# A fused graph-attention and mixture-of-experts kernel: the last counted level of expert tiles closed five token tiles into its group, and the token groups placed every 10 slots instead of 11

## Chip, cores and metric

One core of one Trainium2 chip. The metric is the device time of one execution, in microseconds. A change is called faster or slower when the median of several runs moves against the kernel before; the runs of the kernel before lie between 631.03 and 632.58 us.

## What is computed

```python
x = x + gnn(layernorm(x), edges, weight, attn_l, attn_r)        # 6250 rows of 256
...
x = x + ffn(layernorm(x), gate_w, gate_b, W1, b1, W2, b2)
...
# ffn, for n rows:
probs = softmax(xf @ gate_w + gate_b)                           # 8 experts
top2_vals, top2_idx = top_k(probs, 2)
out = sum over experts e of  cw[:, e] * (gelu(xf @ W1[e] + b1[e]) @ W2[e] + b2[e])
```

The reference computes every expert on every row and weights by zero where an expert is not among the row's two. The kernel sorts the (row, expert) pairs by expert, computes each pair once and adds the two results of a row at the end.

## The kernel before

Rows are handled in 49 **token tiles** of 128 rows, seven tiles to a **group** (groups 0 to 6). A first stage (until about 120 us) transforms all rows and writes tables to HBM. After it everything runs on one axis of **slots**, a loop that each engine walks in the same order (`for s in range(-2, ...)`), waiting for the others by semaphores.

In every slot TensorE serves **expert tiles**: 105 tiles of 128 dispatched rows, each of one expert. In slot s, TensorE does the second product of the tile that is three slots old, transposes the tile loaded from `dispatched_rows` (`turn_x`, L1292; tile q is turned in slot q + 2 from tile 7 on), transposes the gelu output, and does the first product of the tile turned a slot before. VectorE forms the low halves of the float32 splits (`x_low`, L1228; `h_low`, L1235), ScalarE the high halves, the gelu and the store to `expert_rows` (L778).

Between the pieces of the expert tiles, ScalarE and VectorE work on token groups, at slots that tables fix relative to `BASES[g]`:

- `front(g)` on VectorE, at offsets 0 to 4. It begins (L1003) with a wait for the group's gathers by GpSimd (L593 and L596, 14 indirect DMAs, two for each token tile), and ends with the graph layer's output.
- ScalarE's squares at offsets 5 and 6; `back(g)` on VectorE at offsets 7 to 18: gate logits, top two, and at offset 10 `posi` (L1137), the row in `dispatched_rows` of each pair. The ranks behind it are small matmuls of TensorE (`ranks(g)`, L1358 to L1364).
- GpSimd, strictly in this order: scatters of group g (L605, 14 indirect DMAs, behind `posi` of g), gathers of group g + 2, scatters of group g + 1, and so on.
- At offset 17, TensorE transposes a one-hot table (L1373), which waits for the tile list `ti` (L957) that VectorE makes at offset 16.

**Levels.** Before all rows are dispatched, some expert tiles are already full: after k token tiles at least 2k - 7 of them. `READY` lists for each counted group where the next **level** begins; the tiles of a level may be read once the groups it counts are scattered. With `FULL = (0, 1, 2, 3, 4)` the last level holds tiles 63 to 104 and waits for all groups, their scatters, and for eight padding DMAs that SyncE issues (`pads`, L445) just ahead of the level's first load (L459).

**Combine.** `complete(k)` is the number of expert tiles that must be stored before the two expert rows of token tile k's rows can be read. GpSimd then gathers them (L619, two indirect DMAs for each token tile, 98 in all, in the order of k), VectorE adds them (L1243, L1245), SyncE stores `out`. `complete` is 77 for token tiles 0 to 34, 91 for 35 to 41, and 105 for the last seven. VectorE's place for combine k is `COMB[k]`: eight slots behind the tile that it needs, then one every 0.72 slot.

Of the kernel before, what the change touches and what calls it, by code (L numbers as in the profile page):

```python
# [10 lines left out]
ALU = mybir.AluOpType  # L11
# [4 lines left out]
P = 128  # L16
TOP = 2
GT = 7
# [11 lines left out]
CR = 7  # L30
SIZES = (7, 7, 7, 7, 7, 7, 7)
FULL = (0, 1, 2, 3, 4)
EARLY_BIAS = 50

BUBBLES = {1: 4}
# [1 line left out]

BASES = {3: 13, 4: 24, 5: 35, 6: 46}  # L40
FRONT = ((0, 2, 1), (1, 1, 0), (2, 2, 1), (3, 2, 2), (4, 2, 1))
BACK = ((7, 1, 1), (8, 2, 1), (9, 1, 0), (10, 0, 1), (12, 0, 1), (16, 1, 1), (18, 1, 0))
EXPS = ((1, 0, 1),)
# [2 lines left out]
RANKS, ONE_HOT = 10, 17  # L46
FIRST_FRONT = {1: ((4, 0, 4), (5, 0, 10)), 2: ()}
FIRST_BACK = {1: (), 2: ((10, 2, 1), (11, 1, 0), (12, 0, 1), (14, 1, 1), (15, 1, 0), (18, 1, 0)),
              6: ((53, 1, 1), (54, 2, 1), (55, 1, 0), (56, 0, 1), (57, 1, 1), (58, 1, 0), (60, 1, 0))}
FIRST_EXPS = {1: ((4, 0, 1),), 2: ((7, 0, 1),)}  # L50
FIRST_SQUARES = {1: ((6, 0, 7),), 2: ((8, 0, 7),)}
FIRST_NORMS = {1: ((7, 0, 7),), 2: ((10, 2, 2), (11, 2, 1))}
FIRST_RANKS = {1: (8, 9), 2: (12, 18), 6: (56, 59)}

STARVED = {7: ((2, 0, 4), (1, 1, 6)), 8: ((1, 1, 4), (2, 0, 5), (1, 1, 1), (2, 0, 5), (2, 1, 2))}
LAST_EXP, WEIGHTS = 12, 16
# [28 lines left out]
def gnn_moe(nc, n, x, edges, gw, attn_l, attn_r, gate_w, gate_b, w1, b1, w2, b2, out):  # L85
    D = x.shape[1]
    H, DH = attn_l.shape
    E = gate_w.shape[1]
# [4 lines left out]
    NT = NP // P  # L93
    SEVENS = NT // GT
    GROUPS = len(SIZES)
    LAST = GROUPS - 1
    START = [sum(SIZES[:g]) for g in range(GROUPS + 1)]
    GROUP = [g for g in range(GROUPS) for _ in range(SIZES[g])]
# [6 lines left out]
    TILES, DUMMIES = pieces(n, E)  # L105
# [9 lines left out]
    assert DUMMIES <= GT and WIDTH == HC * D and CAP % P == 0 and P == 2 * DH and KC == 2 and H == 4 and E == 8  # L115


    READY = [2 * START[g + 1] - (E - 1) for g in FULL]
    FROM = FULL[-1]
    CEILS = GROUPS - FROM  # L120
    NF = len(FULL)
    LEVELS = NF + 1

    def level(q):
        return sum(q >= r for r in READY)

    def complete(k):

        return min(TILES, 2 * START[max(FROM, GROUP[k]) + 1] + E - 1)

# [42 lines left out]
    with ExitStack() as ctx:  # L175
        def sb(name, shape, dt=F32):
            return ctx.enter_context(nc.sbuf_tensor(name, shape, dt))
# [4 lines left out]
        bank = [ctx.enter_context(nc.psum_tensor(f"bank{i}", [P, 512], F32)) for i in range(8)]  # L182
# [7 lines left out]
        ones = sb("ones", [P, P], BF16)  # L190
# [31 lines left out]
        both16 = sb("both16", [P, GT, E], BF16)  # L222
        rank = sb("rank", [P, GT, E])
        posf = sb("posf", [P, GT, TOP])
        posi = sb("posi", [P, NT, TOP], I32)
        filled = sb("filled", [P, GROUPS + 1, E])
        filled_i = sb("filled_i", [1, E], I32)
        tnow = sb("tnow", [P, (CEILS + 1) * E])
        tdown = sb("tdown", [P, CEILS * E])
# [20 lines left out]
        with ExitStack() as early:  # L250
# [50 lines left out]
        s_dummies, s_lev, s_fill, s_pads, s_em, s_gexp, s_oht, s_oh = (  # L301
            sem(k) for k in ("s_dummies", "s_lev", "s_fill", "s_pads", "s_em", "s_gexp", "s_oht", "s_oh"))
# [26 lines left out]

        rank_bank = bank[7][:, 0:GT * E]  # L330
        count_bank = bank[7][:, GT * E:GT * E + E]
        oh_bank = bank[7][:, 512 - P:512]
        square_bank = bank[7][:, P - 32:P - 32 + D]
        assert GT * E + E <= P - 32

        def seven_rows(dram, g):
            return dram[g * (GT * P):(g + 1) * (GT * P), :].rearrange("(p t) c -> p t c", p=P)
# [25 lines left out]
        def planned(s, where, first, steady):  # L363

            before, after = [], []
            for g in range(1, GROUPS):
                for at, b, a in first[g] if g in first else ((BASES[g] + o, b, a) for o, b, a in steady):
                    if at == s:
# [4 lines left out]
        def ranks_slot(g):  # L373
            return FIRST_RANKS[g] if g in FIRST_RANKS else (BASES[g] + RANKS, BASES[g] + ONE_HOT)

# [10 lines left out]
        def _(sp):  # L386
# [60 lines left out]
            def load_tile(j):  # L447
                lev = level(j)
                if j == 0 or level(j - 1) < lev:
                    until = START[FULL[lev] + 1] if lev < NF else NT  # L450
                    for k in range(START[FULL[lev - 1] + 1] if lev else 0, until):
                        sp.wait_ge(s_scat[SLOT[k]], 32 * use(k))
                    if lev == NF:
                        sp.wait_ge(s_pads, 16 * E)
                    sp.wait_ge(s_lev, lev + 1)
                if j >= XR:
                    sp.wait_ge(p_xT, j - XR + 1)
                r = sp.value_load(ti[j:j + 1, 0, lev:lev + 1], min_val=0, max_val=XS_ROWS - P)
                sp.dma_start(xin[:, j % XR, :], xs[ds(r, P), :]).then_inc(p_xin[j % XR], 16)  # L459
# [183 lines left out]
        def _(act):  # L643
# [145 lines left out]
            for s in range(-2, V[-1] + 5):  # L789
# [7 lines left out]
                for j in AT_S.get(s, ()):  # L797
                    if j < EARLY_BIAS:
                        y_out(j)
                for j in AT_STORE.get(s, ()):  # L800
                    store_tile(j)
                parts(s, 1)
                if s == BASES[LAST] + LAST_EXP:
                    act.wait_ge(s_em, 1)
# [4 lines left out]
        def _(dve):  # L809
            t = Steps(dve, s_steps)  # L810
# [19 lines left out]
            for c in range(KC):  # L830
                for ci in range(KC):
                    m = bank[7][:, (ci * KC + c) * W2:(ci * KC + c + 1) * W2]
# [66 lines left out]
            def full_tiles(g):  # L899
# [16 lines left out]
                t.wait()  # L916
                yield from places(1, FULL.index(g))

# [40 lines left out]
            def last_tiles():  # L959

                A = slice(0, CEILS * E)
                t.did(dve.tensor_scalar(tdown[:, A], filled[:, FROM + 1:GROUPS + 1, :].rearrange("p l e -> p (l e)"),
                                        1.0 / P, (P / 2 - 0.5) / P, ALU.mult, ALU.add))
                t.wait()
                t.did(dve.tensor_scalar(scr[:, A], tdown[:, A], MAGIC, -MAGIC, ALU.add, ALU.add))
                t.wait()
                t.did(dve.tensor_tensor(tnow[:, E:(CEILS + 1) * E].rearrange("p (l e) -> p l e", e=E),
                                        scr[:, A].rearrange("p (l e) -> p l e", e=E),
                                        tnow[:, 0:E].unsqueeze(1).to_broadcast([P, CEILS, E]), ALU.max))
                t.wait()  # L970
                t.did(dve.tensor_tensor(tnew[:, A], tnow[:, E:(CEILS + 1) * E], tnow[:, A], ALU.subtract))
                t.wait()
                t.did(dve.tensor_tensor_scan(uend[:, A], one_l[:, A], tnew[:, A], utotal[:, 0:1], ALU.mult, ALU.add))
                t.wait()
                t.did(dve.tensor_tensor(offs[:, A], tnow[:, E:(CEILS + 1) * E], uend[:, A], ALU.subtract))
                t.did(dve.tensor_tensor(ustart[:, A], uend[:, A], tnew[:, A], ALU.subtract))
                yield
                t.wait()
                yield from places(CEILS, NF)

            def one_hot(lev):

                dve.wait_ge(s_oht, lev + 1)
                at = slice(READY[lev - 1] if lev else 0, READY[lev] if lev < NF else TILES)
                dve.tensor_copy(oh[:, at], oh_bank[:, at]).then_inc(s_oh, 1)
# [86 lines left out]
            def back(g):  # L1072
                m, b0, x0 = SIZES[g], BASE[g], OWN[g]
# [42 lines left out]
                else:  # L1116
# [5 lines left out]
                dve.wait_ge(s_x2st[g % 2], 16 * sum(XN[g % 2:g + 1:2]))  # L1122
                dve.memset(gx[:, b0:b0 + m, D - 1:D], 1.0)
                t.did(dve.tensor_tensor(rank[:, N, :], rank_bank[:, 0:m * E].rearrange("p (t e) -> p t e", e=E),
                                        filled[:, g, :].unsqueeze(1).to_broadcast([P, m, E]), ALU.add))
                t.did(dve.tensor_tensor(filled[:, g + 1, :], count_bank, filled[:, g, :], ALU.add))
                t.wait()
                t.did(dve.tensor_tensor(mask[:, N, :, :], mask[:, N, :, :],
                                        rank[:, N, :].unsqueeze(2).to_broadcast([P, m, TOP, E]), ALU.mult))
# [9 lines left out]
                if g in FULL:  # L1139
                    yield from full_tiles(g)  # L1140
                if g == LAST:
                    dve.tensor_copy(filled_i[:, :], filled[0:1, GROUPS, :]).then_inc(s_fill, 1)
                    t.wait()
                    dve.sem_inc(s_em, 1)
                    yield from last_tiles()
# [102 lines left out]
            def add_bias2(j):  # L1248
                dve.wait_ge(p_y, j + 1)
                dve.wait_ge(p_yst[j % YR], 16 * (j // YR))  # L1250
                lev = level(j)
                if j == EARLY_BIAS:
                    dve.wait_ge(s_b2, 16)
# [15 lines left out]
            for s in range(-2, END):  # L1269
# [3 lines left out]
                for j in AT_S.get(s, ()):  # L1273
                    if j >= EARLY_BIAS:
                        add_bias2(j)
                if s in AT_H:
                    h_low(AT_H[s])
                parts(s, 1)
                if s == BASES[LAST] + WEIGHTS:
                    run(back_of[LAST], 1)  # L1280
# [8 lines left out]
        def _(pe):  # L1289
# [61 lines left out]
            def ranks(g):  # L1351
                pe.wait_ge(s_both, g + 1)
                if g:
                    pe.wait_ge(s_pos, g)
                    pe.wait_ge(s_oh, sum(f < g for f in FULL))
                n_g = SIZES[g]
                r = rank_bank[:, 0:n_g * E].rearrange("p (t e) -> p t e", e=E)
                pe.matmul(r, upper[:, :], both16[:, 0:n_g, :], start=True, stop=False)  # L1358
                for i in range(n_g - 1):
                    m = n_g - 1 - i  # L1360
                    pe.matmul(r[:, i + 1:n_g, :], ones[:, :], both16[:, i:i + 1, :].to_broadcast([P, m, E]),
                              start=False, stop=i == n_g - 2)
                for i in range(n_g):
                    ins = pe.matmul(count_bank, ones[:, :], both16[:, i, :], start=i == 0, stop=i == n_g - 1)  # L1364
                ins.then_inc(s_ranks, 1)
# [69 lines left out]
            def second_product(j, at):  # L1435
# [8 lines left out]
                if j == 0 or level(j - 1) < level(j):  # L1444
                    pe.wait_ge(s_oh, level(j) + 1)
                if j < EARLY_BIAS:
                    pe.matmul(o, oh[:, j:j + 1].to_broadcast([P, P]), br[:, HID:HID + D], start=False, stop=False)
# [63 lines left out]
```

## Time and profile before

| what | value |
|---|---|
| median of 3 runs | 631.19 us |
| lowest, highest | 631.03, 632.58 us |
| the profiled execution's own time | 632.16 us |
| its span | 630.4 us |
| TensorE busy | 485.6 us (77%) |
| VectorE busy | 362.8 us (58%) |
| ScalarE busy | 304.6 us (48%) |
| GpSimd busy | 311.6 us (49%) |
| mean granted TensorE clock | 0.891 |

The profile is one execution. Busy times are shares of the whole span and hide that its stages have different limits: the rows further down are therefore taken from single stages. In a row of the timeline the first number is the start in us from the span's start, the second the duration; a bracket gives the idle time before it and what ended it.

### The profile page before, as it was taken

What the parts mean: (1) busy time and instruction counts of PE and PEld (TensorE: products, weight loads), DVE (VectorE), ACT (ScalarE), POOL (GpSimd) and SP (SyncE); (2) the same over time, 40 slices, a digit from 0 to 9 for tenths busy, and PEclk for the clock granted to TensorE, in tenths of its full rate; (3) what the DMA queues carried; (4) which work ended last, traced back from release to release, by engine and by line L of the source; (5) the groups of instructions that cost most, each with busy time, mean ns of one, the idle gap of its engine ahead of it and who ended that gap; (6) DMA issues with size and microseconds to landing.
All of it is one profiled execution on the core that took longest, in us unless ns stands there. A gap on an engine that the chain in (4) does not pass through costs nothing.

```text
span 630.4 us, 13185 instructions
## 1 busy us (share of the span) xinstructions
PE 485.6 (77%) x3084; PEld 422.0 (67%) x3084; DVE 362.8 (58%) x1186; ACT 304.6 (48%) x680; POOL 311.6 (49%) x352
## 2 busy tenths in 40 slices
PE   5696899388220899989989999999999999993000
PEld 4564666268120688978979989899999999993000
DVE  1687559025682485784686757553444477775332
ACT  2473885245332666756658666644444444440000
POOL 6500008477247777476475621600000677777773
PEclk9797999879665799997999999999999999998555
DMA  7929697673416547456366452532224589988762
GB/s 259 356 84 299 203 281 217 213 241 89 147 50 213 154 159 246 131 179 205 118 198 195 147 177 89 195 122 69 85 68 127 150 254 281 272 262 271 207 199 86
DMA packets 84886, 114.97 MB, mean 182 GB/s; under 512 B 12940, under 2 KB 72788, under 8 KB 84688
## 3 DMA queue, kind: packets, MB, share of 16 engines
q1 hardware_dynamic: 49136, 54.98, 28.0%
q0 software_dynamic: 13440, 34.36, 18.4%
q10 hardware_dynamic: 22240, 24.80, 11.6%
q8 instruction: 32, 0.52, 0.4%
q14 instruction: 38, 0.31, 0.2%
HBM read 64.70 MB, written 49.47 MB: 181 GB/s over the span
## 4 chain that ended last, share of the span: by engine, by line
PE 53%; issue 12%; DVE 11%; POOL 9%; DMA 5%; ACT 5%; ACTq 2%; SPq 1%; POOLq 0%; DVEq 0%
PE bank L1418 6%; PE bank L1450 6%; PE bank L1443 6%; PE bank L1419 6%; PE bank L1442 6%; PE bank L1422 6%; PE bank L1431 6%; PE bank L1330 5%; PE bank L1292 4%; POOL dispatched_rows L605 4%; POOL gx L619 3%; DMA xr<-x,edge 2%; DVE gx L1043 2%; DMA xin<-dispatched_rows 1%; DVE gx L1064 1%
## 5 line engine op out<-in xcount | busy, mean ns | idle before, releaser
L619 POOL DMA_INDIRECT gx<-expert_rows,posi x98 | 100.5, 1026 | 112.3 <-DMA expert_rows<-yb 90.0
L605 POOL DMA_INDIRECT dispatched_rows<-gx,posi x98 | 103.9, 1060 | 92.6 <-DVE posi L1137 36.3
L1228 DVE TENSOR_TENSOR xTlo<-bank,xThi 128x256 fp32r<-128x256 f32 x105 | 44.4, 423 | 129.9 <-ACT xThi L749 128.1
L1442 PE MATMUL bank<-w2hi,hThi 128*128 x420 | 106.2, 285 | 0.2 <-ACT yb L764 0.2
L1443 PE MATMUL bank<-w2lo,hThi 128*128 x420 | 105.5, 284 | 0.0
L1418 PE MATMUL bank<-w1hi,xThi 128*128 x210 | 95.0, 452 | 2.2 <-issue 1.3
L758 ACT ACTIVATE hb<-bank 128x512 f32<-128x512 f32 x105 | 62.9, 599 | 57.3 <-PE bank L1422 56.3
L749 ACT ACTIVATE xThi<-bank 128x256 fp32r<-128x256 f32 x105 | 40.3, 384 | 102.8 <-PE bank L1292 102.0
L1419 PE MATMUL bank<-w1lo,xThi 128*128 x210 | 85.4, 406 | 0.0
L1442 PEld LDWEIGHTS bank<-w2hi,hThi 128*128 128x128 f32 x420 | 80.6, 192 | 4.9 <-issue 0.6
L1443 PEld LDWEIGHTS bank<-w2lo,hThi 128*128 128x128 f32 x420 | 80.6, 192 | 4.5
L1235 DVE TENSOR_TENSOR hTlo<-bank,hThi 128x512 fp32r<-128x512 f32 x105 | 71.8, 684 | 20.3 <-ACT hThi L770 19.6
L1330 PE MATMUL bank<-wcat,turned 128*128 128x309 f32 (+2 forms) x252 | 75.0, 420 | 5.7 <-ACT turned L667 5.6
L1450 PE MATMUL bank<-w2hi,hTlo 128*128 x420 | 68.9, 287 | 4.0 <-DVE hTlo L1235 4.0
L1292 PE MATMUL bank<-ident,xin 128*128 128x128 f32 x210 | 42.2, 284 | 36.3 <-DMA xin<-dispatched_rows 32.5
L1422 PE MATMUL bank<-w1hi,xTlo 128*128 x210 | 67.0, 401 | 0.0
L770 ACT ACTIVATE hThi<-bank 128x512 fp32r<-128x512 f32 x105 | 62.7, 598 | 7.6 <-PE bank L1431 3.8
L1431 PE MATMUL bank<-ident,hb 128*128 128x128 f32 x420 | 63.6, 274 | 1.4 <-ACT hb L758 1.4
L1450 PEld LDWEIGHTS bank<-w2hi,hTlo 128*128 128x128 f32 x420 | 58.6, 194 | 4.2 <-DVE hTlo L1235 4.2
L1330 PEld LDWEIGHTS bank<-wcat,turned 128*128 128x128 f32 x252 | 43.9, 199 | 17.3 <-ACT turned L667 8.8
L1292 PEld LDWEIGHTS bank<-ident,xin 128*128 128x128 f32 x210 | 26.0, 144 | 39.5 <-DMA xin<-dispatched_rows 24.8
L1431 PEld LDWEIGHTS bank<-ident,hb 128*128 128x128 f32 x420 | 49.9, 142 | 1.6 <-ACT hb L758 1.6
(206 smaller groups left out, 782.7 us busy)
## 6 DMA issues: line engine op xcount, KB each, us to landing
xin<-dispatched_rows SPq DMA_DIRECT2D x105, 128.0 KB
expert_rows<-yb ACTq DMA_DIRECT2D x105, 128.0 KB
xa<-x SPq DMA_DIRECT2D x7, 896.0 KB, 7.5
gnn_rows<-gx ACTq DMA_DIRECT2D x7, 896.0 KB, 5.1
xr<-gnn_rows SPq DMA_DIRECT2D x49, 128.0 KB, 3.3
out<-xr SPq DMA_DIRECT2D x49, 128.0 KB, 3.2
xr<-x ACTq DMA_DIRECT2D x5, 896.0 KB, 7.2
transformed_rows<-xt SPq DMA_DIRECT2D x7, 604.0 KB, 5.2
```

Of the source, the lines that this page charges most:

```text
L605: pool.indirect_dma_start(xs, bass.IndirectOffsetOnAxis(posi[:, k, i:i + 1], 0), gx[:, SLOT[k], 0:D], None, bounds_check=XS_ROWS - 1, oob_ ...
L619: pool.indirect_dma_start(gx[:, c + i * GT, 0:D].bitcast(I32), None, ys, bass.IndirectOffsetOnAxis(posi[:, k, i:i + 1], 0), bounds_check=X ...
L1235: dve.tensor_tensor(hTlo[:, j % 2, :], bank[3 + j % 2][:, :], hThi[:, j % 2, :].bitcast(F32), ALU.subtract).then_inc(p_hlo, 1)
L1292: ins = pe.transpose(to[:, c * P:(c + 1) * P], src[:, c * P:(c + 1) * P], ident[:, :])
L1330: ins = pe.matmul(row_bank(i)[:, 0:b - a], turned[:, i % RING, c * P:(c + 1) * P], wcat[:, c, a:b], start=c == 0, stop=c == KC - 1)
L1418: pe.matmul(o, lhs, weights(w1hi, at, c * HID, HID), start=c == 0, stop=False)
L1419: pe.matmul(o, lhs, weights(w1lo, at, c * HID, HID), start=False, stop=False)
L1422: ins = pe.matmul(o, xTlo[:, j % 2, c * P:(c + 1) * P], weights(w1hi, at, c * HID, HID), start=False, stop=c == KC - 1)
L1431: ins = pe.transpose(bank[3 + j % 2][:, c * P:(c + 1) * P], hb[:, j % 2, c * P:(c + 1) * P], ident[:, :])
L1442: pe.matmul(o, lhs, weights(w2hi, at, c * D, D), start=c == 0, stop=False)
L1443: pe.matmul(o, lhs, weights(w2lo, at, c * D, D), start=False, stop=False)
L1450: ins = pe.matmul(o, hTlo[:, j % 2, c * P:(c + 1) * P], weights(w2hi, at, c * D, D), start=False, stop=c == HC - 1)
```

## The change

The last counted level now closes five token tiles into group 4 (token tile 33) and no longer at the group's end: it counts 33 token tiles, so that level 5 begins at expert tile 2 * 33 - 7 = 59 and no longer at 63. `complete` falls from 77 to 73 for token tiles 0 to 32; the others keep theirs. For the count after five tiles TensorE makes five more small matmuls in group 4 and VectorE one more addition; the last level's tables have four rows of experts, not three. The bases of groups 4, 5 and 6 move from 24, 35, 46 to 23, 33, 43, with the places of group 6 that are written out moved by three slots.

```diff
+PART = 5
...
-BASES = {3: 13, 4: 24, 5: 35, 6: 46}
+BASES = {3: 13, 4: 23, 5: 33, 6: 43}
...
-              6: ((53, 1, 1), (54, 2, 1), (55, 1, 0), (56, 0, 1), (57, 1, 1), (58, 1, 0), (60, 1, 0))}
+              6: ((50, 1, 1), (51, 2, 1), (52, 1, 0), (53, 0, 1), (54, 1, 1), (55, 1, 0), (57, 1, 0))}
...
-FIRST_RANKS = {1: (8, 9), 2: (12, 18), 6: (56, 59)}
+FIRST_RANKS = {1: (8, 9), 2: (12, 18), 6: (53, 56)}
...
-    READY = [2 * START[g + 1] - (E - 1) for g in FULL]
     FROM = FULL[-1]
-    CEILS = GROUPS - FROM
+    PARTED = START[FROM] + PART
+    COUNTED = [START[g + 1] for g in FULL[:-1]] + [PARTED]
+    READY = [2 * k - (E - 1) for k in COUNTED]
+    CEILS = GROUPS - FROM + 1
...
-        return min(TILES, 2 * START[max(FROM, GROUP[k]) + 1] + E - 1)
+        return min(TILES, 2 * (PARTED if k < PARTED else START[GROUP[k] + 1]) + E - 1)
...
-                    until = START[FULL[lev] + 1] if lev < NF else NT
-                    for k in range(START[FULL[lev - 1] + 1] if lev else 0, until):
+                    for k in range(COUNTED[lev - 1] if lev else 0, COUNTED[lev] if lev < NF else NT):
...
-                t.did(dve.tensor_tensor(filled[:, g + 1, :], count_bank, filled[:, g, :], ALU.add))
+                if g == FROM:
+                    t.did(dve.tensor_tensor(filled[:, FROM + 1, :], part_bank, filled[:, g, :], ALU.add))
+                t.did(dve.tensor_tensor(filled[:, row(g + 1), :], count_bank, filled[:, row(g), :], ALU.add))
...
+                if g == FROM:
+                    for i in range(PART):
+                        pe.matmul(part_bank, ones[:, :], both16[:, i, :], start=i == 0, stop=i == PART - 1)
```

How the moved bases change an engine's order shows on VectorE in slot 23, where group 3's `posi` and group 4's `front` now meet. These are its rows before, from the slot's `x_low` on; `xTlo` is `x_low`, `hTlo` is `h_low`, and `ln<-gx` is the first instruction of `front(4)`, the one that waits for the gathers:

```order
L1228 TENSOR_TENSOR xTlo<-bank,xThi 128x256
L1235 TENSOR_TENSOR hTlo<-bank,hThi 128x512
L1123 MEMSET gx 128x7
L1124 TENSOR_TENSOR rank<-bank,filled 128x56
L1126 TENSOR_TENSOR filled<-bank,filled 128x8
L1128 TENSOR_TENSOR mask<-mask,rank 128x112
L1131 TENSOR_REDUCE posf<-mask 128x14
L1137 CAST posi<-posf 128x14
L1228 TENSOR_TENSOR xTlo<-bank,xThi 128x256
L1003 TENSOR_TENSOR ln<-gx 128x14
```

And these in the changed kernel, in the same slot (the lines have moved by 10 to 12):

```order
L1240 TENSOR_TENSOR xTlo<-bank,xThi 128x256
L1013 TENSOR_TENSOR ln<-gx 128x14
...
L1247 TENSOR_TENSOR hTlo<-bank,hThi 128x512
L1133 MEMSET gx 128x7
L1134 TENSOR_TENSOR rank<-bank,filled 128x56
L1138 TENSOR_TENSOR filled<-bank,filled 128x8
L1140 TENSOR_TENSOR mask<-mask,rank 128x112
L1143 TENSOR_REDUCE posf<-mask 128x14
L1149 CAST posi<-posf 128x14
```

The first ten instructions of `front(4)` now stand between `x_low` and `h_low`, ahead of `posi` of group 3. The same holds in slot 33 (`front(5)` ahead of `posi` of group 4) and slot 43 (`front(6)` ahead of `posi` of group 5).

On TensorE the ranks of group 4 (its slot is 33, before it was 34) read in the changed kernel:

```order
L1370 MATMUL bank<-both,upper 128x56
...
L1373 MATMUL bank<-both,ones 128x8
L1377 MATMUL bank<-both,ones 128x8 x5
L1379 MATMUL bank<-both,ones 128x8 x7
L1304 MATMUL bank<-ident,xin 128x128 x2
```

The row with x5 is the added count of the first five tiles; the row under it, the count of all seven, was there before.

## Rows read from the trace of the kernel before

**Rows 1.** The page, costliest groups: busy us, mean ns | idle before.

```profile
L619 POOL DMA_INDIRECT gx<-expert_rows,posi x98 | 100.5, 1026 | 112.3 <-DMA expert_rows<-yb 90.0
```

**Rows 2.** Timeline of POOL, first and last of the 98 combine gathers.

```profile
490.89 1.04 POOL L619 DMA_INDIRECT gx<-expert_rows,posi  x1 [82.71 <-DMA expert_rows<-yb]
...
619.99 0.99 POOL L619 DMA_INDIRECT gx<-expert_rows,posi  x1 [0.30 <-issue]
```

**Rows 3.** Timeline of ScalarE's queue: store of expert tile 76, stores of 103 and 104.

```profile
486.18 0.34 ACTq L778 DMA_DIRECT2D expert_rows<-yb  x1
...
576.15 1.39 ACTq L778 DMA_DIRECT2D expert_rows<-yb  x2
```

**Rows 4.** Windows: us, busy of each engine with counts, PEclk, DMA share, GB/s.

```profile
418.52:463.76 45.24, 45.24 (x314) 41.63 (x313) 18.80 (x39) 20.59 (x39) 0.00 (x0) 1.00 0.26 83
```

**Rows 5.** Timeline of PE: transposes of expert tiles 41, 43, 59, 63 and 72.

```profile
337.88 0.38 PE L1292 MATMUL bank<-ident,xin 128*128 128x128 f32 x2
...
345.39 0.42 PE L1292 MATMUL bank<-ident,xin 128*128 128x128 f32 x2
...
404.60 0.38 PE L1292 MATMUL bank<-ident,xin 128*128 128x128 f32 x2
...
418.52 0.38 PE L1292 MATMUL bank<-ident,xin 128*128 128x128 f32 x2
...
449.84 0.38 PE L1292 MATMUL bank<-ident,xin 128*128 128x128 f32 x2
```

**Rows 6.** Timeline of DVE, slots 23 and 24: group 3's posi, group 4's front.

```profile
257.56 0.42 DVE L1228 TENSOR_TENSOR xTlo<-bank,xThi 128x256 fp32r<-128x256 f32 x1 [0.83 <-ACT xThi L749]
258.05 0.69 DVE L1235 TENSOR_TENSOR hTlo<-bank,hThi 128x512 fp32r<-128x512 f32 x1
258.67 0.20 DVE L1124 TENSOR_TENSOR rank<-bank,filled 128x56 f32<-128x56 f32 x1
...
259.60 0.17 DVE L1137 CAST posi<-posf 128x14 int32<-128x14 f32 x1
...
261.23 0.17 DVE L1003 TENSOR_TENSOR ln<-gx 128x14 f32<-128x14 f32 x1
...
263.09 0.69 DVE L1235 TENSOR_TENSOR hTlo<-bank,hThi 128x512 fp32r<-128x512 f32 x1
...
264.99 0.42 DVE L1228 TENSOR_TENSOR xTlo<-bank,xThi 128x256 fp32r<-128x256 f32 x1
```

**Rows 7.** Timeline of POOL: group 3's first scatter, group 5's last gather.

```profile
260.61 1.02 POOL L605 DMA_INDIRECT dispatched_rows<-gx,posi  x1 [6.02 <-DVE posi L1137]
...
295.92 0.95 POOL L596 DMA_INDIRECT gx<-src_scores,edge  x1 [0.30 <-issue]
```

**Rows 8.** The chain that ended last: landing of group 3's last gather.

```profile
216.28 2.78 DMA gx<-src_scores,edge
```

**Rows 9.** Timeline of DVE: front of group 3 begins behind that landing.

```profile
219.18 0.18 DVE L1003 TENSOR_TENSOR ln<-gx 128x14 f32<-128x14 f32 x1 [1.02 <-DMA gx<-src_scores,edge]
```

**Rows 10.** Timeline of PE: the one-hot transposes of groups 3 and 4.

```profile
283.89 0.33 PE L1373 MATMUL bank<-ident,eqt 128*128 128x128 f32 x1 [2.05 <-DVE ti L957]
...
330.10 0.33 PE L1373 MATMUL bank<-ident,eqt 128*128 128x128 f32 x1 [2.42 <-DVE ti L957]
```

**Rows 11.** Windows behind those two waits, columns as in rows 4.

```profile
283.00:291.00 8.00, 6.50 (x27) 5.68 (x28) 1.88 (x11) 4.89 (x15) 5.87 (x8) 0.61 0.93 305
...
329.00:336.00 7.00, 5.70 (x37) 5.03 (x38) 2.88 (x16) 6.01 (x18) 5.17 (x7) 1.00 1.02 342
```

**Rows 12.** Timeline of SyncE's queue at the last level: load 62, pads, loads from 63.

```profile
402.28 0.33 SPq L459 DMA_DIRECT2D xin<-dispatched_rows  x1
403.37 8.91 SPq L445 DMA_DIRECT2D dispatched_rows<-xr  x8
414.79 5.19 SPq L459 DMA_DIRECT2D xin<-dispatched_rows  x5
```

**Rows 13.** Timeline of POOL: last scatter of group 6.

```profile
407.19 0.99 POOL L605 DMA_INDIRECT dispatched_rows<-gx,posi  x1 [0.30 <-issue]
```

More of the change, by code:

```diff
@@ L115, in gnn_moe, with row @@
     assert DUMMIES <= GT and WIDTH == HC * D and CAP % P == 0 and P == 2 * DH and KC == 2 and H == 4 and E == 8
-    READY = [2 * START[g + 1] - (E - 1) for g in FULL]
     FROM = FULL[-1]
-    CEILS = GROUPS - FROM
+    PARTED = START[FROM] + PART
+    COUNTED = [START[g + 1] for g in FULL[:-1]] + [PARTED]
+    READY = [2 * k - (E - 1) for k in COUNTED]
+    CEILS = GROUPS - FROM + 1
+    assert FULL == tuple(range(FROM + 1)) and 0 < PART < SIZES[FROM]
+    def row(g):
+        return g if g <= FROM else g + 1
     NF = len(FULL)
@@ L225, in gnn_moe @@
         posi = sb("posi", [P, NT, TOP], I32)
-        filled = sb("filled", [P, GROUPS + 1, E])
+        filled = sb("filled", [P, GROUPS + 2, E])
         filled_i = sb("filled_i", [1, E], I32)
@@ L331, in gnn_moe @@
         count_bank = bank[7][:, GT * E:GT * E + E]
+        part_bank = bank[7][:, GT * E + E:GT * E + 2 * E]
         oh_bank = bank[7][:, 512 - P:512]
         square_bank = bank[7][:, P - 32:P - 32 + D]
-        assert GT * E + E <= P - 32
+        assert GT * E + 2 * E <= P - 32
         def seven_rows(dram, g):
@@ L961, in last_tiles @@
                 A = slice(0, CEILS * E)
-                t.did(dve.tensor_scalar(tdown[:, A], filled[:, FROM + 1:GROUPS + 1, :].rearrange("p l e -> p (l e)"),
+                t.did(dve.tensor_scalar(tdown[:, A], filled[:, FROM + 1:GROUPS + 2, :].rearrange("p l e -> p (l e)"),
                                         1.0 / P, (P / 2 - 0.5) / P, ALU.mult, ALU.add))
@@ L1124, in back @@
                 t.did(dve.tensor_tensor(rank[:, N, :], rank_bank[:, 0:m * E].rearrange("p (t e) -> p t e", e=E),
-                                        filled[:, g, :].unsqueeze(1).to_broadcast([P, m, E]), ALU.add))
-                t.did(dve.tensor_tensor(filled[:, g + 1, :], count_bank, filled[:, g, :], ALU.add))
+                                        filled[:, row(g), :].unsqueeze(1).to_broadcast([P, m, E]), ALU.add))
+                if g == FROM:
+                    t.did(dve.tensor_tensor(filled[:, FROM + 1, :], part_bank, filled[:, g, :], ALU.add))
+                t.did(dve.tensor_tensor(filled[:, row(g + 1), :], count_bank, filled[:, row(g), :], ALU.add))
                 t.wait()
@@ L1141, in back @@
                 if g == LAST:
-                    dve.tensor_copy(filled_i[:, :], filled[0:1, GROUPS, :]).then_inc(s_fill, 1)
+                    dve.tensor_copy(filled_i[:, :], filled[0:1, GROUPS + 1, :]).then_inc(s_fill, 1)
                     t.wait()
```

## The prediction

> **What bounds the kernel now.** I read the end first. The costliest group of the page is GpSimd's gathers of the combine, 98 of them, with an idle time of 82.7 us ahead of the first that ended on a store of expert rows [rows 1, 2]. The timeline of GpSimd shows what follows: the first starts at 490.89, the last at 619.99, so 129.10 us for 97 steps, 1.331 us each, where one takes 1.0 and 0.3 lies between [rows 2]. That is an engine that never waits for long. The span ends at 630.4, some 10 us after the last gather, which is the landing, VectorE's two additions and the last store. So the end hangs on one thing: when the 98 gathers may start. They start when expert tile 76 is stored; its store is issued at 486.18 and the gather follows 4.71 us later [rows 2, 3].
>
> What sets that store is TensorE. From tile 63 (turned at 418.52) on it is busy without a gap at the full clock: 45.24 of 45.24 us for 13 tiles, 3.48 us each, at a granted clock of 1.00 [rows 4, 5]. Ahead of it lies the stretch with the token groups, in which GpSimd's scatters and gathers, VectorE's fronts and the expert tiles wait for each other. The reader is to see two chains: a line of tiles (TensorE) and a loop (GpSimd and VectorE), and that the change pulls on both.
>
> **The change, part by part.**
>
> *complete 77 to 73.* The first gather then waits for tile 72, four tiles earlier: 4 x 3.48 = **13.9 us less**, if the line of tiles stays where it is. Are the 98 gathers held up later? Token tiles 42 to 48 need all 105 tiles, that is, their 85th gather does. The store of tile 104 ends its issue at 577.5 [rows 3]; with the 4.71 us above it is usable at 582.3 less its 0.34 of issue, 581.9, which is 91.0 behind the first gather. With the start four tiles earlier against the line it is 104.9 behind. GpSimd gets to its 85th gather 84 x 1.331 = 111.8 us behind the first. That leaves 6.9 us, and a stall of the whole line moves both alike. Tiles 33 and 34 (need 77) and 35 to 41 (need 91) are reached with more to spare. So nothing of the 13.9 is given back there. VectorE's places of the combine move by the same four slots.
>
> *Counts.* Five matmuls of 128x8 on TensorE and one addition of 128x8 on VectorE. No matmul of 8 columns costs more than the 0.33 us of a 128-column transpose [rows 10], so 1.7 us is the upper bound and 0 the lower; they run overlapped and lie in slot 33, where TensorE will wait anyway (below). I take 0.
>
> *Groups every 10 slots.* Here is the cost. GpSimd's order is scatters of g, gathers of g + 2, and VectorE's `front(g + 2)` waits for these gathers. Before, `front(5)` stood 12 slots behind `posi` of group 3; now it is 10, and the same for group 4 and `front(6)`. The loop in time, from rows:
>
> - `posi` ends at 259.77, the first scatter starts at 260.61: 0.84 [rows 6, 7].
> - From there to the start of group 5's last gather, 14 scatters and 13 gathers later: 295.92 - 260.61 = 35.31, 28 issues back to back [rows 7].
> - From the start of a group's last gather to the front behind it: 219.18 - 216.28 = 2.90, of which the landing is 2.78 [rows 8, 9].
>
> That is 39.05 us, and ten slots of 3.5 to 3.6 us are 35 to 36. So **the loop, not the tiles, will set when `front(5)` and `front(6)` begin**. From the order of VectorE above, the two first parts of a front (261.23 to 263.09, 1.86 us) now also stand ahead of `posi`, then `h_low` (258.67 - 258.05 = 0.62), then `posi`'s part (258.67 to 259.77, 1.10): 3.58 us from the front's start to `posi` [rows 6]. On the clock of before, since nothing ahead of slot 23 moves:
>
> - `posi` of group 3: 259.77 + 1.86 = 261.6 (group 4's gathers have landed, its front does not wait).
> - `front(5)`, slot 33: 261.6 + 39.05 = 300.7. `posi` of group 4: 304.3.
> - `front(6)`, slot 43: 304.3 + 39.05 = 343.3.
>
> Slot 43 is where TensorE turns tile 41, at 337.88 [rows 5], and VectorE would reach its front about a microsecond later. It waits some 4.5 us, and has the slot's remaining work behind the wait: 1.86 + 1.10 and, from 263.09 to 264.99, 1.90 for `h_low` and the front's third part, 4.86 in all [rows 6]. So `x_low` of slot 44 (tile 42) starts at 348.2 and ends near 348.6. Queued behind it is TensorE's transpose of tile 43, which may not overwrite the bank: 348.7 instead of 345.39 [rows 5]. **The line of tiles is 3.3 us late.** It is so whether or not the waits at slots 30 and 33 change: a delay there is swallowed by the wait at 343.3. The one at slot 33 (tile 31) leaves its mark only on VectorE and TensorE between 300 and 343.
>
> *The clock.* A wait of TensorE can cost more than itself. After the wait of 2.05 us at 283.89 the granted clock over the next 8 us is 0.61, that is, half speed (1.2 GHz) for 6.2 of the 8 us, which loses 8 x 0.39 = 3.1 us; after the one of 2.42 us at 330.10 it stays at 1.00 [rows 10, 11]. One each way. The new wait is longer than both, so I take the drop: **another 3.1 us**, bounds 0 and 3.1.
>
> *The one-hot waits.* These two waits come of `ti` being late while ScalarE's squares of the next group hold up VectorE. The squares move one slot ahead of the one-hot of the group before, `ti` stays one slot ahead of it. I expect waits of about 2 us again; both lie ahead of 343.3 and are swallowed.
>
> *The last level at tile 59.* Its first load waits for all scatters and for the pads. Before, the pads run from 403.37 and load 63 follows at 414.79, 3.73 ahead of the transpose at 418.52, without a wait of TensorE [rows 5, 12]. The pads begin behind the load of the tile before (402.28), wherever that is, so that path shifts with the line, four tiles for four tiles. The scatters don't: group 6's `posi` is 8 slots ahead of the transpose of tile 59, and was 9 ahead of that of tile 63. The last scatter ended at 408.18; with 2.90 it was down at 411.1, 3.7 ahead of the load [rows 9, 12, 13]. One slot of 3.6 us eats that and leaves about 0. Cost 0, bound 1.
>
> **The sum.** 13.9 less, 3.3 more, 3.1 more: 7.5 us less, 632.16 - 7.5 = 624.7 for an execution like the profiled one. That one was 1.0 above the median of the runs, so **623.7 us** against 631.19. Without the clock's drop 620.6.
>
> The Trainium skill ("DMA: Bandwidth & Descriptors", section "Anatomy of one DMA — SWDGE (gpsimd) path") puts the fixed cost of a DMA from GpSimd at about 2.0 us, most of it the receipt of the last write. The trace has 2.78 for such a landing [rows 8]; by the page both turns of the loop would be 0.8 shorter and the time, as an estimate, 622.1. I go by the row.
>
> **The rivals.**
>
> - *The waits are absorbed.* VectorE has slack of a slot against TensorE, and the loop could run faster than in rows 7. For it: group 3's front waited 1.02 us [rows 9] and the kernel went on. Against: 39.05 is nearly all issue time of GpSimd, which nothing shortens. The whole 13.9 remains: 617.3.
> - *It costs more than once.* VectorE has 4.86 us of group work in slots of 3.5 us, three times. If it doesn't catch up before the squares and `back` of group 6, TensorE gets a second wait like those of rows 10 (2.0 to 2.4) and a second drop of the clock (3.1) behind tile 43: about 5 more, 628.8.
> - *Slower: the last level isn't ready.* If group 6's last scatter lands late, tile 59 waits for it. My estimate has it at about 411.1 - 10.8 + 3.3 = 403.6, with the load due at 404.60 + 3.3 - 3.73 = 404.2. Each microsecond over is one lost. If it isn't earlier than before, the transpose is at 418.5, the start of the combine where it was, and the idle time brings the clock down once more: 634.3. It turns into a loss from about 7.5 us of lateness on, less the clock. Against it: the places of group 6 are relative to slots, so they move with the line, and no gathers stand ahead of its scatters on GpSimd.
> - *No change.* The combine starts earlier but the last seven token tiles wait for tile 104: it would take 6.9 us of extra delay of the last tiles against tile 72, for instance by VectorE standing in combines that wait for GpSimd. About 630.5.
>
> **How the numbers follow.** The loop costing once 0.61 (drop of the clock 0.37, none 0.24), absorbed 0.06, more than once 0.20, no change 0.05, slower 0.08. The likeliest is 623.7; its own range with and without the clock's drop is 620.6 to 624.7. The range from the absorbed case to the one that costs twice, 617 to 629, leaves out the last two. 0.3% (1.9 us) is about what a measurement of this kernel can tell from no change: faster 0.86, within 0.05, slower 0.09.
>
> **What would show it.** In the changed kernel's profile: the first gather of the combine near 480 to 484, again 98 in a row at 1.33 us; the front of group 6 on VectorE begins near 343.3 with a wait for `gx<-src_scores` in its bracket, that of group 5 near 300.7; the transpose of tile 43 near 348.7, and the clock below 1.00 in the 7 us behind it; from tile 59 on 3.48 us per tile. The prediction is wrong if tile 59's transpose has a wait for `xin`, if the fronts don't wait, or if GpSimd pauses among the 98.

## The result, and the profile after

Nine runs of the changed kernel have a median of 624.47 us (621.25 to 627.79) beside nine of the kernel before with 631.63 (630.43 to 634.11): a ratio of 0.9878, interval 0.9848 to 0.9908. It is 7.2 us faster (by the interval 5.8 to 9.6); 7.5 were forecast. The profiled execution took 624.47 us with a span of 622.7.

The end looks as before. GpSimd's timeline has the first gather of the combine at 484.35 where it was 490.89 [rows 2], and the last at 612.25; columns are start, duration, engine, line, operation, with the idle time before it in brackets.

```profile
484.35 1.04 POOL L629 DMA_INDIRECT gx<-expert_rows,posi  x1 [77.63 <-DMA expert_rows<-yb]
...
612.25 1.00 POOL L629 DMA_INDIRECT gx<-expert_rows,posi  x1 [0.30 <-issue]
```

That is 127.90 us for the 97 steps (129.10 before), and again 10.4 us from there to the end of the span. On ScalarE's queue stand the store of tile 72, which the combine now waits for, and those of tiles 103 and 104:

```profile
481.53 0.34 ACTq L788 DMA_DIRECT2D expert_rows<-yb  x1
...
584.91 1.38 ACTq L788 DMA_DIRECT2D expert_rows<-yb  x2
```

From the first store to the first gather 2.82 us pass, where it was 4.71 with tile 76 [rows 2, 3]: store landings vary. TensorE transposes tiles 41, 43, 59 and 72 at these times:

```profile
346.87 0.42 PE L1304 MATMUL bank<-ident,xin 128*128 128x128 f32 x2
...
354.09 0.38 PE L1304 MATMUL bank<-ident,xin 128*128 128x128 f32 x2
...
413.76 0.38 PE L1304 MATMUL bank<-ident,xin 128*128 128x128 f32 x2
...
459.08 0.38 PE L1304 MATMUL bank<-ident,xin 128*128 128x128 f32 x2
```

Against rows 5 they are 9.0, 8.7, 9.2 and 9.2 us later. Part of that is not the change: tile 21, in slot 23, the last place where both kernels do the same, is at 258.57 here and was at 256.40, so this execution entered the stretch 2.2 us late. That is not a mark of the change: among the runs further down, the kernel before with one small edit passes tile 21 at 258.71, the changed kernel with two at 256.25. The change made the line 7.1 us late. The sum of the two executions: 13.9 less for four tiles, 7.1 more for the line, 2.2 more from the stretch ahead of the change, 1.9 less for the landing of the store, 1.2 less in the 97 steps: 7.7, as the spans say (630.4 and 622.7).

Where the line lost its 7.1 us shows in windows cut at the transposes of tiles 21, 27, 29, 37, 41 and 43 (columns as in rows 4). Before:

```profile
256.40:278.08 21.68, 21.68 (x156) 20.01 (x153) 17.32 (x57) 14.24 (x29) 13.51 (x14) 1.00 0.45 147
278.08:290.98 12.90, 10.24 (x53) 8.94 (x52) 5.53 (x23) 7.24 (x22) 9.86 (x11) 0.76 0.80 254
290.98:320.38 29.40, 29.40 (x216) 27.22 (x216) 21.13 (x97) 20.28 (x42) 15.46 (x16) 0.99 0.42 129
320.38:337.88 17.50, 14.88 (x103) 13.40 (x102) 11.87 (x42) 10.84 (x30) 13.54 (x14) 1.00 0.76 247
337.88:345.39 7.51, 7.51 (x66) 6.95 (x65) 5.59 (x37) 6.68 (x15) 4.00 (x5) 1.00 0.48 131
```

The same tiles after, and one more window behind tile 43:

```profile
258.57:282.23 23.66, 22.80 (x157) 20.06 (x154) 18.28 (x59) 13.22 (x28) 13.21 (x13) 1.00 0.39 124
282.23:295.09 12.86, 9.24 (x53) 7.83 (x52) 6.48 (x33) 8.08 (x24) 9.81 (x11) 0.87 0.84 276
295.09:326.21 31.12, 30.54 (x221) 27.19 (x220) 22.95 (x92) 19.30 (x41) 18.44 (x19) 1.00 0.42 128
326.21:346.87 20.66, 16.76 (x117) 14.91 (x116) 11.44 (x66) 14.75 (x39) 15.01 (x16) 0.92 0.69 221
346.87:354.09 7.22, 7.22 (x56) 6.68 (x53) 5.63 (x30) 4.40 (x8) 1.02 (x1) 1.00 0.27 77
354.09:361.00 6.91, 6.91 (x49) 6.24 (x48) 4.90 (x12) 5.49 (x11) 5.50 (x5) 1.00 0.48 156
```

Length against length: +2.0, 0.0, +1.7, +3.2, -0.3; from tile 43 to tile 59 it is +0.5 and on to tile 72 +0.1. Two windows are slower without a stall of TensorE above 0.3 us (tiles 21 to 27 and 29 to 37: 3.9 us per tile instead of 3.6 and 3.7). In the fourth the clock is below 1.00 where it was not, but in the second it is higher than it was: what the clock takes (one less the granted clock, times the length) is 3.1 us in the second window and 0.3 in the third before, 1.7 in the second and 1.7 in the fourth after. That is 3.4 us in both kernels, so the clock is not where the 7.1 us come from. Nothing is lost at tile 43, and the clock behind it is full. The waits that grew are those of the one-hot transposes, by 1.6 and 1.2 us (they were 2.05 and 2.42 in rows 10):

```profile
289.59 0.33 PE L1388 MATMUL bank<-ident,eqt 128*128 128x128 f32 x1 [3.62 <-DVE ti L967]
...
333.59 0.33 PE L1388 MATMUL bank<-ident,eqt 128*128 128x128 f32 x1 [3.63 <-DVE ti L967]
```

And VectorE at the three slots where a front now stands ahead of `posi`. Per slot the front's first instruction, the `h_low` behind it, and the end of `posi`:

```profile
260.95 0.18 DVE L1013 TENSOR_TENSOR ln<-gx 128x14 f32<-128x14 f32 x1 [0.76 <-DMA gx<-src_scores,edge]
262.81 0.69 DVE L1247 TENSOR_TENSOR hTlo<-bank,hThi 128x512 fp32r<-128x512 f32 x1
264.35 0.17 DVE L1149 CAST posi<-posf 128x14 int32<-128x14 f32 x1
...
304.83 0.18 DVE L1013 TENSOR_TENSOR ln<-gx 128x14 f32<-128x14 f32 x1 [0.77 <-DMA gx<-src_scores,edge]
306.69 0.69 DVE L1247 TENSOR_TENSOR hTlo<-bank,hThi 128x512 fp32r<-128x512 f32 x1
308.31 0.17 DVE L1149 CAST posi<-posf 128x14 int32<-128x14 f32 x1
...
348.08 0.17 DVE L1013 TENSOR_TENSOR ln<-gx 128x14 f32<-128x14 f32 x1
349.93 0.69 DVE L1247 TENSOR_TENSOR hTlo<-bank,hThi 128x512 fp32r<-128x512 f32 x1
```

The front of group 6, for which 4.5 us of waiting were forecast, has no bracket: it did not wait. VectorE came to it at 348.08, and the last gather had been issued at 344.85, so its landing (2.9 us or more behind) and VectorE arrived at nearly the same time. The loop and the line were equally late. Two theories fit that. **A**, the prediction's: the loop of GpSimd sets the front's time, and what delays the line ahead of it costs nothing. **B**: the line is late by itself, through VectorE and the one-hot waits, and the loop is not the limit. The level part was to be separated as well.

### The profile page after: what moved, and what is told of

Read it like the earlier page. It is cut to its first block, busy times and chain, and to the rows that moved or that the text cites. A ratio compares the mean times of both kernels' runs of the same rounds, so it can differ in the third digit from the quotient of the medians.

```text
span 622.7 us, 13196 instructions
## 1 busy us (share of the span) xinstructions
PE 492.4 (79%) x3089; PEld 425.2 (68%) x3089; DVE 362.1 (58%) x1187; ACT 304.4 (49%) x680; POOL 311.2 (50%) x352
## 4 chain that ended last, share of the span: by engine, by line
PE 45%; DVE 17%; issue 12%; POOL 8%; DMA 7%; ACT 6%; ACTq 2%; SPq 1%; POOLq 0%; DVEq 0%
PE bank L1342 5%; PE bank L1433 5%; PE bank L1457 5%; PE bank L1458 5%; PE bank L1465 5%; PE bank L1437 5%; PE bank L1434 5%; PE bank L1446 5%; PE bank L1304 4%; POOL dispatched_rows L615 3%; DVE gx L1053 2%; DMA xr<-x,edge 2%; DMA gx<-src_scores,edge 2%; ACT squares L711 2%; DMA xin<-dispatched_rows 2%
## 5 line engine op out<-in xcount | busy, mean ns | idle before, releaser
L1342 PE MATMUL bank<-wcat,turned 128*128 128x309 f32 (+2 forms) x252 | 78.0, 433 | 4.8 <-ACT turned L677 4.8
L1342 PEld LDWEIGHTS bank<-wcat,turned 128*128 128x128 f32 x252 | 45.8, 208 | 16.8 <-ACT turned L677 7.7
L603 POOL DMA_INDIRECT gx<-transformed_rows,edge x42 | 41.1, 978 | 20.4 <-issue 11.3
```

Of the source, the lines that this page charges most:

```text
L1342: ins = pe.matmul(row_bank(i)[:, 0:b - a], turned[:, i % RING, c * P:(c + 1) * P], wcat[:, c, a:b], start=c == 0, stop=c == KC - 1)
```

## Experiments

### The level part alone

```diff
-BASES = {3: 13, 4: 23, 5: 33, 6: 43}
+BASES = {3: 13, 4: 24, 5: 35, 6: 46}
```

(and the places of group 6 as before; the rest as in the changed kernel.)

> The level part alone: last level from tile 59, complete 73, but the groups at 24, 35, 46 as before. Both theories put the cost of the change on the spacing of the groups, so here the line of tiles should be as before up to tile 58. But group 6's last scatter is down only at about 411.1 on the clock of before, so the transpose of tile 59 should wait until about 414 to 415 where it stood at 404.6: about 10 us lost, most likely with a drop of the clock of up to 3.4 us more. 13.9 less, 10 to 13 more: 628 to 632 us, ratio 0.995 to 1.00. If the level part itself cost something, or the scatters were not what tile 59 waits for, the transpose of tile 59 would be without a wait and the time near 618.

Measured: 627.84 us beside 631.95, ratio 0.9943 (0.9917 to 0.9969). The transpose of tile 59 in this kernel, and SyncE's queue ahead of it:

```profile
411.83 0.69 PE L1304 MATMUL bank<-ident,xin 128*128 128x128 f32 x2 [7.34 <-DMA xin<-dispatched_rows]
```

```profile
386.72 0.33 SPq L469 DMA_DIRECT2D xin<-dispatched_rows  x1
391.37 10.05 SPq L456 DMA_DIRECT2D dispatched_rows<-xr  x8
409.85 1.50 SPq L469 DMA_DIRECT2D xin<-dispatched_rows  x2
```

The pads are out by 401.4, yet the load comes at 409.85: it waited for the last scatter, which GpSimd issues at 406.42. (The pads themselves need less: in the kernel before, the load follows their end by 2.5 us [rows 12].) Tile 59 waits 7.34 us for its data, and the slot behind it, at a clock of 0.54, takes 6.0 us instead of 3.5. Together that is 9.9 us, just under the 10 to 13 expected, which leaves 4.0 of the 13.9: the time is 4.1 under that of the kernel before. So at the old spacing the new level is not ready, and most of the 13.9 us is lost there. The spacing is what makes the level usable.

### The spacing alone

The kernel before with `BASES = {3: 13, 4: 23, 5: 33, 6: 43}` and the places of group 6 to match.

> The spacing alone: groups at 23, 33, 43, levels and complete as before. The line of tiles should be as late as in the changed kernel, about 7 us behind the kernel before from tile 43 to tile 76, and the start of the combine with it: 638 to 639 us, ratio 1.010 to 1.012. If the lateness came of the level part, the time would be that of before, 631 to 632.

Measured: 639.11 us beside 631.95, ratio 1.0103 (1.0059 to 1.0146). 7.2 us slower, as the line's 7.1 us had it. The first gather of the combine is at 498.29.

```profile
498.29 1.04 POOL L619 DMA_INDIRECT gx<-expert_rows,posi  x1 [92.42 <-DMA expert_rows<-yb]
```

TensorE's waits at the two one-hot transposes are 3.61 and 3.63 us here, as in the changed kernel, but the clock behind them falls further. The windows from tile 27 to 29 and from 37 to 41:

```profile
280.28:294.05 13.77, 10.16 (x53) 9.10 (x52) 6.55 (x33) 8.07 (x24) 10.42 (x12) 0.75 0.78 258
324.83:346.09 21.26, 17.63 (x117) 15.99 (x116) 11.50 (x66) 14.76 (x39) 14.98 (x16) 0.84 0.67 216
```

The clock takes 3.4 us in each, 6.8 in all, twice what it takes in the changed kernel; still the tiles from 21 to 59 need 155.1 us here and 155.2 there. So in these two executions a microsecond that the clock takes from TensorE is not simply added to the line.

The two parts measured alone, -4.1 and +7.2, don't add up to the change's -7.2: each needs the other. The spacing buys the level's readiness and costs 7.

### The one-hot transpose a slot later

```diff
-RANKS, ONE_HOT = 10, 17
+RANKS, ONE_HOT = 10, 18
...
-BACK = (... (16, 1, 1), (18, 1, 0))
+BACK = (... (16, 1, 1), (19, 1, 0))
```

> The changed kernel with the one-hot transpose of groups 3, 4 (5, 6 unchanged) one slot later (offset 18, its copy at 19). Theory A, that of the prediction (the loop of GpSimd sets the time of group 6's front, about 347.7 in the changed kernel's trace): the two waits of 3.6 us vanish, but front(6) now waits for its gathers instead, tile 43 is transposed at 351 to 353 instead of 354.1, and the time falls by 1 to 3 us. Theory B (VectorE running a slot late and the two one-hot waits with their drops of the clock make the lateness, the loop does not bind): the waits of 3.63 and the drops of 3.4 us or so are gained whole, 6 to 10 us, near 616.

Measured: 623.53 us, ratio 0.9874 (0.9842 to 0.9907) against the kernel before, 0.9 us under the changed kernel and within its noise; by the ratios it is 0.3, so the 1 to 3 us that theory A expected are at most just reached. Both waits for `ti` are gone, and the fronts of groups 5 and 6 wait instead (VectorE's timeline):

```profile
301.70 0.18 DVE L1013 TENSOR_TENSOR ln<-gx 128x14 f32<-128x14 f32 x1 [3.36 <-DMA gx<-src_scores,edge]
...
345.74 0.18 DVE L1013 TENSOR_TENSOR ln<-gx 128x14 f32<-128x14 f32 x1 [4.48 <-DMA gx<-src_scores,edge]
```

TensorE, 2.6 and 5.3 us after that front began, waits for the `h_low` and then for the `x_low` behind it:

```profile
348.34 0.74 PE L1465 MATMUL bank<-w2hi,hTlo 128*128 x4 [1.72 <-DVE hTlo L1247]
351.04 0.66 PE L1304 MATMUL bank<-ident,xin 128*128 128x128 f32 x2 [1.96 <-DVE xTlo L1240]
```

The window from the transpose of tile 41 to that of tile 44 shows that the clock drops as well:

```profile
339.71:357.37 17.66, 13.98 (x82) 12.47 (x79) 9.61 (x40) 8.74 (x17) 7.88 (x8) 0.81 0.31 92
```

This is the picture that the prediction drew for the changed kernel: 4.48 us of waiting at front(6) (4.5 forecast), `x_low` and tile 43 behind it, then the clock at 0.81 over 17.66 us, which loses 3.4 us. Theory A holds; B, which had 616 us here, falls. The loop was there all the time, hidden behind a line that was equally late.

### The front's first pieces behind posi

```diff
-FRONT = ((0, 2, 1), (1, 1, 0), (2, 2, 1), (3, 2, 2), (4, 2, 1))
+FRONT = ((0, 0, 3), (1, 1, 0), (2, 2, 1), (3, 2, 2), (4, 2, 1))
```

> The changed kernel with all three pieces of front's first slot behind h_low and behind posi (FRONT starts (0, 0, 3)). Theory A: posi of groups 3, 4, 5 comes about 1.9 us earlier in its slot, the loop is that much shorter per turn, h_low is not held up; VectorE ends the slot at the same time. If the order in the slot is what makes VectorE late (h_low 4.2 to 5.3 us behind the transpose, slots of 4.0 us instead of 3.6), tiles 23 to 27 and 32 to 37 return to 3.6 us each and 3 to 4 us are gained, near 621. If it is the amount of work in the slot, x_low of the next slot is as late as in the changed kernel and the time stays within 1 us of 624.5.

Measured: 623.66 us, ratio 0.9880 (0.9846 to 0.9914): 0.8 us under the changed kernel, within its noise. Now no front waits (the fronts of groups 5 and 6 start at 304.18 and 347.89 without a bracket), but the waits for `ti` are back:

```profile
287.55 0.33 PE L1388 MATMUL bank<-ident,eqt 128*128 128x128 f32 x1 [3.34 <-DVE ti L967]
...
331.27 0.33 PE L1388 MATMUL bank<-ident,eqt 128*128 128x128 f32 x1 [3.38 <-DVE ti L967]
```

The slow slots stay: tiles 21 to 27 take 23.6 us and tiles 29 to 37 31.1, 3.9 us each, as in the changed kernel. So it is not the order in the slot that has VectorE late there. That it is the amount of work, a front and a `posi` in one slot, shows where group 4 stands a slot later (two sections down): there tiles 21 to 27 take 21.57 us.

### Both edits together

> The one-hot of groups 3 and 4 one slot later and front's first pieces behind posi, together, in the changed kernel. Loop theory (either limit alone hides the other: with the one-hot moved the fronts of groups 5 and 6 waited 3.4 and 4.5 us for gathers; with posi ahead of front the loop is 1.9 us shorter per turn but the one-hot waits of 3.3 us stay): only together do they pay. front(5) and front(6) wait under 1.5 us, no wait for ti, tile 43 is transposed near 345 where the changed kernel had 354, no drop of the clock between 280 and 400: 6 to 9 us less than the changed kernel, 616 to 618 us. Rival (the two are independent, each worth the 1 us that it gave alone): 622 to 623.

Measured: 615.87 us beside 631.46, ratio 0.9767 (0.9734 to 0.9801). By the medians, two edits worth 0.9 and 0.8 us alone are worth 8.6 together; by the ratios to the kernel before (0.9878, 0.9874, 0.9880, 0.9767) it is about 0 each and 7.0. Each of these ratios has an interval of about 2 us to either side, so the single edits are not told from nothing, and the pair is. The rival, 622 to 623, is out. VectorE's fronts of groups 5 and 6:

```profile
299.95 0.18 DVE L1013 TENSOR_TENSOR ln<-gx 128x14 f32<-128x14 f32 x1 [0.39 <-DMA gx<-src_scores,edge]
...
339.82 0.19 DVE L1013 TENSOR_TENSOR ln<-gx 128x14 f32<-128x14 f32 x1
```

TensorE's one-hot transposes and that of tile 43:

```profile
288.37 0.27 PE L1388 MATMUL bank<-ident,eqt 128*128 128x128 f32 x1
...
328.62 0.27 PE L1388 MATMUL bank<-ident,eqt 128*128 128x128 f32 x1
...
343.52 0.41 PE L1304 MATMUL bank<-ident,xin 128*128 128x128 f32 x2
```

Of these five rows only the front of group 5 has a bracket, with 0.39. And the window from tile 21 to tile 59, 147.48 us:

```profile
256.25:403.73 147.48, 142.29 (x1001) 127.90 (x998) 102.39 (x408) 97.68 (x225) 85.59 (x84) 1.00 0.54 171
```

In the kernel before these tiles took 404.60 - 256.40 = 148.2 us at 11 slots between groups, in the changed one 413.76 - 258.57 = 155.2. The clock stays at 1.00. With both limits eased the line is as short as in the kernel before, and the whole of the four tiles is kept against it. But the kernel before had one-hot waits of its own; the last run below shows what the spacing costs beside a kernel without them.

### Both edits, groups 4 to 6 a slot later

`BASES = {3: 13, 4: 24, 5: 34, 6: 44}`, on top of the run with both edits.

> As the run with both edits, but groups at 24, 34, 44 (and the places of group 6 one slot later): still 10 slots apart, one slot more between group 3 and group 4. If GpSimd's loop still holds something up in the run with both edits, this one has its fronts without any wait; but group 6's scatters come a slot later against tile 59. The changed kernel's load of tile 59 was 3.55 us ahead of its transpose, about one slot: so tile 59 waits between 0 and 2.5 us, and the time is 0 to 3 us above that of the run with both edits. If the last level had slack beyond this, it would be equal or faster.

Measured: 616.02 us beside 631.46, ratio 0.9758 (0.9725 to 0.9791), not to be told from the run with both edits. Tile 59 waits for its load, by 0.92 us:

```profile
402.64 0.44 PE L1304 MATMUL bank<-ident,xin 128*128 128x128 f32 x2 [0.92 <-DMA xin<-dispatched_rows]
```

Of the slot of 3.5 us by which group 6's scatters moved, 0.92 is missing, so at the old place the last level had some 2.6 us of room. That is more than the prediction's working had, which compared the last scatter with the load ("leaves about 0"). What the line loses by the move, 1.0 us between tiles 43 and 59 and 0.4 behind tile 59, it gains ahead of it: tiles 21 to 29 take 29.7 us instead of 32.2, since group 4's front no longer shares a slot with group 3's `posi`.

### The kernel before with the one-hot a slot later

> The kernel before with nothing but the one-hot of groups 3, 4 and 5 a slot later. Before, the fronts had some 3 to 8 us of room against the gathers, so the loop doesn't take the place of the one-hot waits (2.05 and 2.42 us, one drop of the clock worth about 3): 4 to 6 us less than the kernel before, 626 to 628 us, ratio 0.990 to 0.994. If the waits only move to the next thing that VectorE is late for (ScalarE's squares hold it up), 1 to 2 us at most.

Measured: 626.61 us beside 631.46, ratio 0.9920 (0.9892 to 0.9949). 4.9 us for the edit that was worth 0.9 in the changed kernel. (Group 5 has no one-hot transpose, so the edit is the same one: groups 3 and 4.) Here group 6's front starts without waiting,

```profile
346.09 0.18 DVE L1003 TENSOR_TENSOR ln<-gx 128x14 f32<-128x14 f32 x1
```

and over the two places of rows 11 the clock is full:

```profile
280.53:296.00 15.47, 14.67 (x101) 13.13 (x100) 9.87 (x47) 10.27 (x30) 11.82 (x13) 1.00 0.76 250
320.00:336.00 16.00, 15.33 (x105) 13.78 (x104) 10.71 (x43) 9.65 (x29) 12.16 (x13) 1.00 0.78 258
```

With 11 slots between the groups the loop has room, so the line keeps what it gains. In the changed kernel, with 10, it doesn't.

This run is also the fair measure for the one with both edits, which has the same one-hot edit. Beside it that run is 10.7 us faster by the medians, not 13.9. The window from tile 21 to tile 59 in this kernel:

```profile
258.71:400.52 141.81, 139.43 (x997) 127.17 (x994) 100.87 (x404) 98.21 (x226) 82.18 (x82) 1.00 0.53 169
```

That is 141.81 us at 11 slots where the run with both edits needs 147.48 at 10, both at the full clock. So with the two limits eased the spacing still costs 5.7 us on the line: 1.7 in tiles 21 to 27 and 1.8 in 29 to 37, the two stretches with a front and a `posi` in one slot, 1.0 between tiles 43 and 59, and the rest around the one-hots.

## Why the prediction came out as it did

- *The combine hangs on the store of tile 76, then 72, and its 98 gathers run through.* Right: 127.90 us for 97 steps, no pause. The last store of expert rows starts at 584.91 + 1.38 - 0.34 = 585.95 and, with the 2.82 us above, is down at 588.8, 104.4 behind the first gather (104.9 forecast).
- *The counts cost nothing.* Right. The level part alone has them at the old spacing, in slot 34, and its tiles 29 to 37 took 29.34 us where the kernel before took 29.40. (In the changed kernel these tiles took 1.7 us longer, but tiles 21 to 27, without the extra matmuls, 2.0.)

```profile
289.19:318.53 29.34, 29.34 (x222) 27.08 (x221) 21.22 (x98) 20.27 (x42) 16.62 (x18) 1.00 0.43 135
```

- *The loop sets the fronts of groups 5 and 6.* Half right. In time it was: 300.7 and 343.3 were forecast on the clock of before, with the 2.2 us of that execution 302.9 and 345.5; it is 304.8 and 348.1. Most of the difference, about 2 us, comes of landings: the front of group 4, which I had as not waiting, waited 0.76 us (its last gather was issued at 255.64, the front began 5.31 us later), and from the last gather to the front of group 5 it was 3.95 us, where I used 2.90. But front(6) did not wait, which the prediction had named as a sign that it is wrong.
- *The line is 3.3 us late at tile 43, and the clock drops behind it, 3.1 more.* **This is the step that failed.** The sum, 6.4 us, is near the 7.1 measured; its places are wrong. At tile 43 the line lost nothing and the clock was at 1.00. The loss came earlier, +2.0 and +1.7 in slots of 3.9 us with VectorE late, and +3.2 between tiles 37 and 41. The term of 3.1 us for the clock has nothing to answer to: the clock took 3.4 us before and after.
- *The one-hot waits are about 2 us again and are swallowed.* They were 3.6 each, and the clock took 1.7 us behind each of them, where before it took 3.4 behind the first and nothing behind the second. Swallowed is right in effect: the run without them gained 0.9 us, which is within the noise, because front(6) then waited 4.48. I took the line ahead of the loop as unchanged, while it had become as late as the loop; a line with less delay of its own is stopped by the loop at the same place, as that run shows, and that is why the sum held. That the line, by delays which the prediction did not have, was just as late as the loop is luck.
- *The last level at tile 59 costs nothing.* Right: the load of tile 59 went out at 410.21, 3.55 us ahead of the transpose, and no transpose behind it waits. With the groups a slot later it costs 0.9 (groups at 24, 34, 44), with group 6 three slots later 7.3 and 2.6 more in the slot behind (the level part alone).
- *The rivals.* The absorbed case (617.3) needed two edits that the change does not have. *Costs more than once* put a second wait and a second drop behind tile 43; the clock from there to tile 59 is full, and no wait of TensorE is above 0.7 us. *No change* needed the gathers to pause, and they did not. Slower did not come, but its mechanism, tile 59 waiting for the last scatter, is what the level part alone shows.
- The Trainium skill ("DMA: Bandwidth & Descriptors", section "Anatomy of one DMA — SWDGE (gpsimd) path") has about 2.0 us fixed for a DMA from GpSimd. From the issue of a group's last gather to the front that waited for it the runs have 2.90 to 5.31 us here: the measurement decides, and by the page's figure the loop would be shorter than it is.

## What to carry to other kernels

Where an in-order loop on one engine (here GpSimd: 28 indirect DMAs, some 36 us per group) is nearly as long as the period that the schedule gives it, work saved elsewhere is given back at the place where the two meet. Edits that ease one side alone then measure as nothing (0.9 and 0.8 us, within the noise), and have to be tried together (8.6 by the medians, 7.0 by the ratios). When two limits are equally late, neither shows a wait in the profile: take one away and look where the wait appears. And when an edit would also help the kernel before, measure it there too: here that turned 13.9 us kept into 10.7.

## What was not expected of the hardware

- The clock after a wait of TensorE, three kernels at the one-hot of group 3 and 4: after 2.05 us it was 0.61 over 8 us, after 2.42 us 1.00 [rows 10, 11], after 3.62 us 0.87 over 12.86 us and after 3.63 us 0.92 over 20.66 us in the changed kernel, after 3.61 us 0.75 over 13.77 us and after 3.63 us 0.84 over 21.26 us in the one with the spacing alone. So waits of the same length lost 1.7 us each in one kernel and 3.4 each in the other, and one of 2.42 lost nothing. The length of the wait alone does not tell the price.
- The way from the issue of a gather to the instruction that needs it was 2.90 us in the kernel before [rows 8, 9] and 3.95 and 5.31 us at two fronts of the changed one; that of the store of expert rows between 2.82 and 4.71 us.
